# Interleaving the openings of a two-layer transformer kernel: loads split, values, projections and score tiles side by side

### Which function is being tuned?

```python
# layer 0: conv block, pooled attention, mixture of experts (twice modulated by c0 @ wmod0)
h  = ln(modulate(x));  h = h + conv4(ln(h));  hn = ln(h)
q, k, v = hn @ Wq.T + bq, hn @ Wk.T + bk, hn @ Wv.T + bv
h  = h + cumsum(cumsum(q) / n * k) / n * v;  h = h + gelu(ln(h) @ Wb.T) @ Wu.T
x  = x + gate * h                       # then the expert block
# layer 1: attention, 32 query heads, 16 value heads of 64, ALiBi, causal
h  = modulate(ln(x))
qkv = h @ W_qkv
p  = softmax(q @ k.T * 64 ** -0.5 + alibi + causal)
x  = x + gate * ((p @ v) @ W_out)
# then a router of two experts out of eight and two iterations of a gated update
```

### What does the change do?

Loads: the tokens come in four pieces, the conditioning vectors come straight into their columns, the weights are issued from ScalarE's queue, and small rows, late modulation weights and value weights are on queues of their own semaphores. The first normalization no longer waits for the turned weights; weights are turned between its parts and those of the second. In layer 1, step t of 16 makes two value products (banks 4 to 6), one projection for t under 8 (banks 3 and 7 in turn) and two score tiles from step 8 on (banks 0 to 3). The preparation of the late weights goes from VectorE to GpSimd, and the router's first products no longer wait for it.

```diff
@@ sync
-        sp.dma_start(x_tok, x_dram).then_inc(sem("x_loaded"), 16)
+        for c in range(NC):
+            sp.dma_start(x_tok[:, 4 * c:4 * c + 4, :], x_dram[:, 4 * c:4 * c + 4, :]).then_inc(sem(f"x_loaded{c}"), 16)
+        for dst, src in cond_loads:
+            sp.dma_start(dst, src, allow_slow_non_contiguous=True).then_inc(sem("cond_loaded"), 16)
+        sp.dma_start(wmod[:, 0, :], a["L0_wmod"]).then_inc(sem("wmod0_loaded"), 16)
+        sp.dma_start(conv_raw, a["L0_attn_conv_w"].rearrange("o i k -> o (i k)")).then_inc(sem("conv_loaded"), 16)
         sp.wait_ge(sem("rows_cleared"), 1)
-        for dst, src in first_loads:
-            sp.dma_start(dst, src).then_inc(sem("weights_loaded"), 16)
+        for dst, src in row_loads:
+            sp.dma_start(dst, src).then_inc(sem("rows_loaded"), 16)
+        for dst, src in last_loads:
+            sp.dma_start(dst, src).then_inc(sem("last_loaded"), 16)
...
-        sp.wait_ge(sem("norm_out"), nth(5) + NC)
         sp.dma_start(wv, w_qkv[:, KCOL + KV_HEADS * HEAD:]).then_inc(sem("wv_loaded"), 16)
@@ scalar
+        tables("silu_and_others")
+        act.wait_ge(sem("rows_cleared"), 1)
+        for dst, src in weight_loads:
+            act.dma_start(dst, src).then_inc(sem("weights_loaded"), 16)
+        act.wait_ge(sem("cond_loaded"), 32)
+        A(small[:, 32:36], small[:, 36:40], ACT.Silu).then_inc(sem("c_silu"), 1)
         tables(LOG_EXP)
         norm(0)
...
+        for t in range(NT):
+            act.wait_ge(sem("v_done"), 2 * t + 1)
+            A(v_all[:, t, 0:CH], bank[4 + (2 * t) % 3], ACT.Copy).then_inc(sem("v_copied_act"), 1)
+            if t < 8:
+                proj_hi(0, t, t // 4, bank[7 if t % 2 else 3])
+            if t:
+                for T in first_tiles(t - 1):
+                    exp_tile(0, T // 8, T % 8)
@@ vector
+        norm_tail(1)
...
+        shift_gates(0)
+        shift_gates(1)
+        dve.wait_ge(sem("counts_ready"), 1)
         for c in range(NC):
             dve.wait_ge(sem("conv_done"), c + 1)
             V.scalar_tensor_tensor(ch(H0, c), bank[c], vec("L0_attn_conv_b"), ch(H0, c), ALU.add, ALU.add).then_inc(sem("conv_added"), 1)
+            if c < 3:
+                part = recip[:, (0, 342, 683, S)[c]:(0, 342, 683, S)[c + 1]]
+                link(V.reciprocal(part, part))
...
+        for t in range(NT):
+            dve.wait_ge(sem("v_done"), 2 * t + 2)
+            V.tensor_copy(v_all[:, t, CH:2 * CH], bank[4 + (2 * t + 1) % 3]).then_inc(sem("v_copied_dve"), 1)
+            if t < 8:
+                proj_lo(0, t, t // 4, bank[7 if t % 2 else 3])
+            for T in first_tiles(t):
+                bias_tile(0, T // 8, T % 8, T)
+                if T >= 2:
+                    row_inverse(T - 2, (T - 2) // 8, (T - 2) % 8)
@@ tensor
+        pe.wait_ge(sem("wqk_loaded"), 48)
+        for t in range(NT):
+            for hf in range(2):
+                m = 2 * t + hf
+                if m >= 3:
+                    pe.wait_ge(sem("v_copied_act" if hf else "v_copied_dve"), (m - 3) // 2 + 1)
+                MM(bank[4 + m % 3], H0[:, t * P:(t + 1) * P], wv[:, hf * CH:(hf + 1) * CH], start=True, stop=True).then_inc(sem("v_done"), 1)
+            if t < 8:
+                if t >= 2:
+                    pe.wait_ge(sem("proj_lo"), t - 1)
+                proj(0, t, t // 4, bank[7 if t % 2 else 3])
+            elif t < 10:
+                pe.wait_ge(sem("proj_lo"), t - 1)
+            for T in first_tiles(t):
+                scores(0, T // 8, T % 8, T)
...
-        pe.wait_ge(sem("late_ready"), 1)
+        pe.wait_ge(sem("late_loaded"), 16 * len(late_loads))
         for c in range(NC):
             pe.wait_ge(sem("norm_out"), nth(6) + c + 1)
             MM(bank[c][0:32, :], r1, ch(H0, c), start=True, stop=True).then_inc(sem("r1_done"), 1)
```

More of the change, by code:

```diff
@@ L140, in program @@
     b2f = take(3 * P)
+    b2b = take(3 * P // 2).bitcast(BF16)
     assert top[0] <= NT * KV_HEADS * HEAD
-    b2b = take(3 * P // 2).bitcast(BF16)
     masks = take(E, N // 4).bitcast(mybir.dt.uint8)
@@ L218, in program, with first_tiles @@
                  0: [(1, (7,)), (1, ()), (1, ()), (1, ())]}
+    def first_tiles(t):
+        return [T for T in (2 * t - 16, 2 * t - 15) if 0 <= T < FIRST_TILES]
     PROJ_PLAN = {0: {3: 0}, 1: {3: 1, 5: 2, 6: 3}}
@@ L247, in program @@
     block = ctx.enter_context(nc.Block())
-    first_loads = [
+    weight_loads = [
         (wr[:, W_Q, :], a["L0_attn_Wq"]), (wr[:, W_K, :], a["L0_attn_Wk"]), (wr[:, W_V, :], a["L0_attn_Wv"]),
@@ L258, in program @@
         (wr[:, W_FFUP, 0:32], a["L0_ffn_ff_up_w"]),
-        (conv_raw, a["L0_attn_conv_w"].rearrange("o i k -> o (i k)")),
-        (wmod[:, 0, :], a["L0_wmod"]), (wmod[:, 1, :], a["L1_wmod"]),
+    ]
+    cond_loads = [(small[:, 36 + 2 * layer:38 + 2 * layer], a[f"L{layer}_c"].rearrange("b p -> p b")) for layer in range(2)]
+    row_loads = []
+    last_loads = [
+        (wmod[:, 1, :], a["L1_wmod"]),
         (small[:, 0:3], a["L0_ffn_dw_kernel"].rearrange("p o k -> p (o k)")),
@@ L273, in program @@
         for k in range(REPEATED.get(name, 1)):
-            first_loads.append((wr[r:r + n, W_VEC, k * m:(k + 1) * m], flat.rearrange("(n m) -> n m", n=n)))
+            row_loads.append((wr[r:r + n, W_VEC, k * m:(k + 1) * m], flat.rearrange("(n m) -> n m", n=n)))
     late_loads = [
@@ L310, in _ @@
         sp.dma_start(wo[:, :], w_out[0:P, :]).then_inc(sem("wo_loaded"), 16)
-        sp.wait_ge(sem("norm_out"), nth(5) + NC)
         sp.dma_start(wv, w_qkv[:, KCOL + KV_HEADS * HEAD:]).then_inc(sem("wv_loaded"), 16)
-        sp.wait_ge(sem("v_copied_act"), NT)
-        sp.wait_ge(sem("v_copied_dve"), NT)
         v_view = v_all.rearrange("p t (h d) -> p t h d", d=HEAD)
         for b in range(B):
+            sp.wait_ge(sem("v_copied_act"), 8 * b + 8)
+            sp.wait_ge(sem("v_copied_dve"), 8 * b + 8)
             sp.dma_start(v_head[b][:, :, :], v_view[:, 8 * b:8 * b + 8, 0, :]).then_inc(sem(f"v_loaded{b}"), 16)
@@ L380, in _ @@
         link(last)
-        pool.wait_ge(sem("weights_loaded"), 16 * len(first_loads))
+        pool.wait_ge(sem("conv_loaded"), 16)
         for gr in range(4):
@@ L415, in scale_tile @@
             g.tensor_scalar(probs[c][j][h], probs[c][j][h], rowinv[:, 8 * c + i:8 * c + i + 1], 1.0, ALU.mult, ALU.mult).then_inc(sem("probs_ready"), 1)
-        pool.wait_ge(sem("v_copied_act"), NT)
-        pool.wait_ge(sem("v_copied_dve"), NT)
+        pool.wait_ge(sem("norm_out"), nth(5) + NC)
         head_slopes(0)
@@ L440, in _ @@
         g.memset(b2f, 0.0).then_inc(sem("late_cleared"), 1)
+        pool.wait_ge(sem("late_loaded"), 16 * len(late_loads))
+        link(g.tensor_scalar(s2, s2, 0.5, 1.0, ALU.mult, ALU.mult))
+        link(g.tensor_scalar(h2w, h2[:, 0:1].broadcast_to([P, P]), 0.25, 1.0, ALU.mult, ALU.mult))
+        link(g.tensor_copy(b2b, b2f))
+        for k in (32, 64):
+            link(g.tensor_tensor(b2f[k:k + 32, :], b2f[k:k + 32, :], b2b[k:k + 32, :], ALU.subtract))
+            link(g.tensor_copy(b2b[k:k + 32, :], b2f[k:k + 32, :]))
+        link(g.tensor_tensor(b2f[64:96, :], b2f[64:96, :], b2b[64:96, :], ALU.subtract))
+        link(g.tensor_copy(b2b[64:96, :], b2f[64:96, :]))
+        g.sem_inc(sem("late_ready"), 1)
         pool.wait_ge(sem("attn1_added"), NC)
@@ L469, in _ @@
         LOG_EXP = "natural_log_exp_and_others"
+        tables("silu_and_others")
[4 more added lines that the diff above has]
+        A(small[:, 32:36], small[:, 36:40], ACT.Silu).then_inc(sem("c_silu"), 1)
         tables(LOG_EXP)
         norm(0)
-        tables("silu_and_others")
+        for w in (0, 2):
+            act.wait_ge(sem("w_turned"), w + 1)
+            A(wt[:, 4 * w:4 * w + 4, :], bank[4 + w].rearrange("p (s f) -> p s f", s=4), ACT.Copy).then_inc(sem("w_copied_act"), 1)
+        norm(1)
         act.wait_ge(sem("cols_ready"), 1)
[L474 to L480, removed]
+        for n in range(2, 4):
             norm(n)
         tables("gelu_and_others")
+        act.wait_ge(sem("last_loaded"), 16 * len(last_loads))
+        A(small[:, 5:6], small[:, 4:5], ACT.Tanh, scale=0.5).then_inc(sem("shared_w"), 1)
         for c in range(NC):
@@ L517, in _, with proj_hi @@
         norm(5)
[L519 to L524, removed]
+        def proj_hi(gg, n, b, src=bank[7]):
             act.wait_ge(sem("proj_done"), 8 * gg + n + 1)
@@ L528, in proj_hi @@
             if i < 2:
-                A(q_hi_lo[b][0][0:HEAD, cs], bank[7][0:HEAD, :], ACT.Copy)
-                A(q_hi_lo[b][1][HEAD:P, cs], bank[7][HEAD:P, :], ACT.Copy).then_inc(sem("proj_hi"), 1)
+                A(q_hi_lo[b][0][0:HEAD, cs], src[0:HEAD, :], ACT.Copy)
+                A(q_hi_lo[b][1][HEAD:P, cs], src[HEAD:P, :], ACT.Copy).then_inc(sem("proj_hi"), 1)
             else:
-                A(k_hi[b][:, cs], bank[7], ACT.Copy).then_inc(sem("proj_hi"), 1)
+                A(k_hi[b][:, cs], src, ACT.Copy).then_inc(sem("proj_hi"), 1)
         def exp_tile(gg, k, i):
```

(123 more changed lines are left out.)

### Where does the old version spend its time?

The page is one execution under the profiler, slowest core; times in us unless marked ns, Lnnn a source line. Parts: engine busy times, 40 slices in busy tenths (PEclk is TensorE's granted clock), DMA queues, the critical chain, the costliest instruction groups (busy, mean ns, idle before and its releaser), DMA issues.

```text
span 1709.2 us, 26173 instructions
## 1 busy us (share of the span) xinstructions
PE 1569.9 (92%) x7190; PEld 894.3 (52%) x7190; DVE 1103.0 (65%) x2472; ACT 990.2 (58%) x2063; POOL 427.7 (25%) x632
## 2 busy tenths in 40 slices
PE   5878877799999999999999999999999979999994
PEld 4334322466666666666666666666666534344442
DVE  4644843577677777777777777777776555665545
ACT  2334542567666666666766666666666444654443
POOL 2000000243433433433433443443443300000000
PEclk7979987799999999999999999999999989999997
DMA  3000000000000000000000000000000100000000
GB/s 84 0 1 0 0 13 12 4 7 18 12 6 11 17 6 11 17 6 11 17 6 11 10 13 11 9 14 11 6 17 8 48 1 1 0 0 0 1 0 25
DMA packets 53953, 18.99 MB, mean 11 GB/s; under 512 B 43308, under 2 KB 52888, under 8 KB 53912
## 3 DMA queue, kind: packets, MB, share of 16 engines
q1 hardware_dynamic: 53912, 18.49, 4.2%
HBM read 9.04 MB, written 1.05 MB: 6 GB/s over the span
## 4 chain that ended last, share of the span: by engine, by line
PE 77%; DVE 11%; ACT 5%; issue 4%; SPq 1%; DVEq 0%; DMA 0%; POOL 0%; ACTq 0%; POOLq 0%
PE bank L1196 16%; PE bank L1183 12%; PE scores_ps L1157 10%; PE scores_ps L1158 8%; PE bank L1146 7%; PE scores_ps L1295 4%; PE bank L1271 3%; PE bank L1295 3%; PE scores_ps L1140 2%; ACT AR L538 2%; PE bank L1204 2%; DVE AR L850 2%; PE scores_ps L1099 1%; SPq L305 1%; PE scores_ps L1019 1%
## 5 line engine op out<-in xcount | busy, mean ns | idle before, releaser
L415 POOL TENSOR_SCALAR AR<-AR,rowinv 128x640 f32<-128x640 f32 (+7 forms) x512 | 375.5, 745 | 654.8 <-DVE rowinv L857 654.7
L850 DVE CUSTOM_DVE_ANT_0 AR<-scores_ps,AR 128x640 f32<-128x640 f32 (+7 forms) x512 | 371.6, 755 | 146.2 <-PE scores_ps L1158 135.9
L538 ACT ACTIVATE AR<-AR,negmax 128x640 f32<-128x640 f32 (+7 forms) x512 | 392.4, 769 | 15.8 <-DVE negmax L850 14.8
L1183 PEld LDWEIGHTS bank<-consts,AR 128*128 128x128 f32 x2304 | 264.4, 141 | 153.9 <-issue 95.9
L1183 PE MATMUL bank<-consts,AR 128*128 128x128 f32 x2304 | 326.8, 276 | 12.2 <-DVE AR L883 9.4
L562 ACT ACTIVATE AR<-bank 128x512 f32<-128x512 f32 (+3 forms) x384 | 187.1, 487 | 235.4 <-PE bank L1183 233.9
L1196 PE MATMUL bank<-AR,v_head 128*64 128x512 f32 (+3 forms) x1536 | 290.1, 498 | 0.0
L883 DVE COPY AR<-bank 128x512 f32<-128x512 f32 (+3 forms) x384 | 211.3, 550 | 103.4 <-PE bank L1183 102.4
L1157 PE MATMUL scores_ps<-k_hi,qA 128*128 128x512 f32 (+3 forms) x384 | 153.2, 399 | 10.0 <-DVE negmax L850 8.5
L1196 PEld LDWEIGHTS bank<-AR,v_head 128*64 128x64 f32 x1536 | 93.2, 136 | 114.5 <-issue 95.3
L1157 PE MATMUL scores_ps<-k_hi,qB 128*128 128x512 f32 (+3 forms) x384 | 142.4, 371 | 0.5 <-DVE negmax L850 0.3
(11 more groups left out here) (258 smaller groups left out, 1949.6 us busy)
## 6 DMA issues: line engine op xcount, KB each, us to landing
v_head<-AR SPq DMA_DIRECT2D x32, 256.0 KB, 2.9
wq<-in_L_attn_W_qkv SPq DMA_DIRECT2D x16, 64.0 KB, 1.8
wk<-in_L_attn_W_qkv SPq DMA_DIRECT2D x32, 32.0 KB, 1.8
wo<-in_L_attn_W_out SPq DMA_DIRECT2D x16, 64.0 KB, 1.8
out<-AR SPq DMA_DIRECT2D x4, 256.0 KB, 2.9
AR<-in_L_wmod SPq DMA_DIRECT2D x2, 384.0 KB
AR<-in_L_ffn_expert_w SPq DMA_DIRECT2D x1, 768.0 KB
AR<-in_L_ffn_expert_w SPq DMA_DIRECT2D x1, 512.0 KB
```

What stands on the lines that cost most here:

```text
L415: g.tensor_scalar(probs[c][j][h], probs[c][j][h], rowinv[:, 8 * c + i:8 * c + i + 1], 1.0, ALU.mult, ALU.mult).then_inc(sem("probs_ready"), 1)
L538: A(probs[c][j][h], biased[i % 2][:, 0:width[c][j]], ACT.Exp, scale=-1.0, bias=negmax[:, 8 * c + i:8 * c + i + 1], accum_out=rowsum[:, 8 * ...
L850: V.tensor_tensor_reduce(out=biased[i % 2][:, 0:n], in0=sp_[:, 0:n], in1=bias_tab[h][:, S - n:S], scale=-HEAD ** -0.5, scalar=3e38, op0=AL ...
L1183: t = nc.tensor.transpose(bank[4 + h][:, j * P:(j + 1) * P], probs[c][j][h][:, s * P:(s + 1) * P], ident)
```

### What were the times without the change?

| what | value |
|---|---|
| median of 3 executions | 1714.1 us (1708.02 to 1714.55) |
| profiled execution | 1710.97 us, span 1709.2 us |
| TensorE busy | 1569.9 us (92%) |
| VectorE busy | 1103.0 us (65%) |
| ScalarE busy | 990.2 us (58%) |
| GpSimd busy | 427.7 us (25%) |

### What was expected?

The prediction took each of three changed stretches to be bound by a chain across engines, not one full engine. From 1714 us it subtracted 36 (attention opening), 15 (kernel opening) and 6 (before the router), giving 1657 us, range 1643 to 1674.

### What happened to the run time?

New time over old: 0.9635, so faster.

The changed kernel takes 1650.57 us (median of 4, 1646.76 to 1650.87) against 1712.97 us for the kernel before (median of 4, 1708.02 to 1714.55): a ratio of 0.9635, 95% interval 0.961 to 0.966. The profiled execution has a span of 1649.1 us against 1709.2, 60.1 us less.

The account below looks back on a forecast made before the run.

Parts of the forecast that it names:

- TensorE becomes the bound of the attention's opening: Opening of the attention layer: work side by side takes 46 us plus 2 us for last exponentials, instead of 84.5; gain 36 us.
- The wait for one bank kept the projections slow: Attention opening's projections: TensorE busy 15.69 of 33 us at clock 0.57, as one bank makes each wait for two readers.
- The opening of the kernel gives 15 us: Kernel start: normalization and modulation run while rows are issued; convolution starts near 32 instead of 50.2 us; gain 15 us.
- the 3 us taken back: Kernel opening: VectorE's gate arithmetic and reciprocal between convolution and second centering cost 3 of the 18 us gained.
- Ahead of the router, 6 us: Before the router: VectorE's preparation goes to GpSimd, four products of 6.07 us can start under the normalization's tail; gain 6 us.
- The heads stay untouched: Attention heads after the first head's opening: the rest of the heads was forecast to be untouched.
- The rival: Attention and kernel openings: lockstep queues and strided conditioning loads erase gains, adding some 10 us, 1724 us; slower given 0.02.

### Why was the prediction right, and where its terms were off?

The main cause of the gain of 62.4 us (1712.97 to 1650.57) is the new opening of layer 1's attention: values, projections and score tiles of the first head are made side by side, with two banks for the projections instead of one. With this part alone put back into three blocks and one bank the kernel took 1681.28 us, and the stretch between the normalization and the first head's loop took 83.1 instead of 49.6 us. Of these 33.5 us, 19.9 came with a second bank for the projections (three blocks with two banks: 63.2 us), and 13.6 with filling the remaining waits with other products; by the times of the whole kernel the two shares are 14.6 us (1681.28 to 1666.65) and 16.1. What the side by side order brings with one bank was not run. The gain of the stretch against the kernel before, 36.9 us, has 3.4 us more, for the value weights that are now loaded ahead of time.

- **TensorE becomes the bound of the attention's opening: right.** The prediction added the three blocks by engine and got 46 us for TensorE at full clock, plus 2 us for the last exponentials, up to the first head's transposes. To that event the stretch took 47.6 us (224.48 to 272.04), and 2.0 us more to the first copy of the table above, as in the kernel before. Two small misses cancel in part: the products took 44.0 us, and 3.2 us lie behind the last tile. In the 44.4 us from the first value to the last tile TensorE was busy for 44.13. VectorE (30.8 us) and ScalarE (25.7 us) fit beside it. The granted clock was 0.93, then 1.00: the first two values ran at the lower of the two levels (3.52 us instead of 1.72), the rest at the upper.
- **The wait for one bank kept the projections slow: right, and twice over.** In the blocks with one bank each projection waited for ScalarE's and VectorE's parts, 33.0 us in all, and TensorE ran at a granted clock of 0.57: all but the first projection stood in the chain with 2.09 us. With two banks the clock was 1.00, one took 1.14 us, and the block 15.0 us. Of the 18.0 us saved there, 6.9 were TensorE's busy time (15.65 to 8.71); the rest were waits. The Trainium skill (TensorE: Matmul & The Clock Gate, Part 1) says that this clock has two levels, 1.2 and 2.4 GHz, set by how busy the array was; 2.09 against 1.14 us for one and the same product agrees with a stretch mostly at the lower level and one at the upper.
- **The opening of the kernel gives 15 us: right in its mechanism, too low by some 2 us.** The forecast was that the first normalization and the modulation run while the parameter rows are still being issued. The convolution started at 32.1 us, where about 32 was forecast, against 50.23. The term that was mis-sized is the 3 us taken back for VectorE's gate arithmetic and reciprocals. They do lie on the chain: the last addition behind the convolution is held until 48.17 us, while its products end near 46. But the first scan still comes 17.6 us earlier, 0.5 us less than the convolution's 18.1, since the centering of the other three chunks runs meanwhile: it ends 4.2 us behind the convolution's products (45.95 to 50.11), against 3.4 before. With the old opening alone put back the kernel took 1667.22 us, 16.7 us more.
- **Ahead of the router, 6 us: the sum was near, its terms were not.** VectorE's preparation was to go to GpSimd and the router's first four products to start under the normalization. Behind the normalization's last output the change saved 10.1 us up to the router's choice (14.85 to 4.79): 3.9 us of preparation, 5.0 us of the first products (6.07 to 1.05) and 1.1 us of the second ones (4.80 to 3.68). The forecast put this at 6, too low by 4, and put what is given back on either side at nothing, where it was 4.8 us; that the two misses nearly cancel is luck. With the preparation alone put back on VectorE the stretch took 13.15 us, so 8.4 us belong to the move; the other 1.7 us are products that ran faster there too than in the kernel before (9.17 us against 10.87), for which no run shows the cause.
- **What was given back.** Ahead of that stretch, from the last addition into ACC to the normalization's end, the time rose from 12.50 to 14.70 us: GpSimd's preparation falls into VectorE's additions to x, and TensorE's granted clock drops behind them. With the preparation back on VectorE it was 12.50 us again. In the kernel with three blocks and one bank, where GpSimd prepares at the same moment, it was 13.06 us at full clock. So at least 0.6 us of the 2.2 come with the move each time, and 1.6 us hang on the clock, which did not always drop. After the choice, up to the first mask product, the time rose from 13.16 to 15.75 us, with the preparation on VectorE to 14.56. Nearly all of it lies in the six pieces of products right behind the choice (3.05, 5.50 and 4.44 us); why they slowed down is not shown. The net worth of the move was 5.0 us between the two traces.
- **The heads stay untouched: right.** 1032.4 us before, 1032.8 after.
- **The sum.** 36 + 15 + 6 = 57 us were forecast and 62.4 measured by the medians, 60.1 by the two spans: 36.9, 17.6 and 5.3 us in the three stretches, and 1.0 us between them that was not looked for, less 0.6 us in the heads and at the end. The rival, in which lockstep and the strided loads undo everything, found no place in the trace: the conditioning vectors, loaded straight into their columns, landed 6.1 to 7.1 us after their issue, beside the token loads, and no reader of a projection is on the chain.

### What carries over to other kernels?

Where blocks that share engines follow each other and one of them leaves the bounding engine waiting for its readers, add up the work of all blocks by engine and interleave: here the sum for TensorE, 46 us and 2 behind it, foretold the stretch, 47.6 us, and giving the waiting block a second bank alone brought about half of the gain (19.9 of 33.5 us in the stretch, 14.6 of 30.7 in the whole kernel). Work out TensorE's share at the clock that the full stretch will be granted, since short products between waits ran at 0.57 here and cost nearly twice as much. Work that is moved off the critical engine should be looked at where it lands: 3.9 us of preparation left VectorE's chain, and 0.6 to 2.3 us came back ahead of it in four traces, where it ran beside VectorE's additions.

### What did the runs show of the hardware?

VectorE's additions to x, which read two operands from SBUF, were slower while GpSimd worked: 976 ns each beside GpSimd's preparation, 748 ns without it, in the kernel before and with the preparation put back. The Trainium skill (SBUF — State Buffer, Who interferes with whom) says that a VectorE instruction with two SBUF inputs contends with a GpSimd instruction that reads SBUF; the trace agrees, with the four additions 0.94 us longer in sum (3.68 against 2.74 us) beside a GpSimd subtraction of 1.19 us and a copy of 0.84 us. The addition just ahead of them, into ACC, reads one of its operands from PSUM; it took 0.69 us both beside a GpSimd subtraction and without one.

The larger part of that give-back was TensorE's clock. Busy time by stretch (TensorE first, granted clock ahead of the last two figures), the centering behind those additions, of the changed kernel and then of the one with the preparation on VectorE:

```profile
1309.60:1314.20 4.60, 4.53 (x7) 1.94 (x8) 1.59 (x3) 1.76 (x3) 2.75 (x10) 0.63 0.01 2
```

```profile
1308.50:1311.00 2.50, 2.50 (x7) 1.11 (x6) 0.73 (x2) 1.75 (x3) 1.70 (x9) 1.00 0.01 3
```

The first additions came late by tenths of a microsecond, TensorE stood 1.66 us for the first operand instead of 1.57, and seven pieces of work then took 4.53 us at a granted clock of 0.63 instead of 2.50 at 1.00. The order of the events suggests that the delay brought the clock down, but the kernel with three blocks and one bank speaks against it as the whole cause. There the additions were as slow (977 ns each) and TensorE stood for the same 1.66 us, yet the clock stayed at 1.00. The chain of the changed kernel, then of that one:

```profile
1307.51 2.12 DVE X L946 x2
...
1309.67 4.54 PE scores_ps L1049 x6
```

```profile
1340.29 2.12 DVE X L943 x2
...
1342.45 2.90 PE scores_ps L1046 x6
```

With the old opening of the kernel the clock dropped (0.70 over the same centering) though TensorE stood only 1.57 us. So in three of the four traces in which GpSimd prepares the clock dropped here (0.63, 0.64, 0.70), and in neither of the two in which VectorE does; what decides it is not shown.
